# Rows of the stacked Q and K interleaved over 48 partitions, with the orders of the engines laid out anew

**Profile.** The page is one execution under the profiler, slowest core; times in us unless marked ns, Lnnn a source line. Parts: engine busy times, 40 slices in busy tenths (PEclk is TensorE's granted clock), DMA queues, the critical chain, the costliest instruction groups (busy, mean ns, idle before and its releaser), DMA issues.

```text
span 117.6 us, 2813 instructions; the slowest of 8 cores (114.1 to 117.6 us)
## 1 busy us (share of the span) xinstructions
PE 96.8 (82%) x1053; PEld 84.9 (72%) x1053; DVE 74.2 (63%) x203; ACT 60.0 (51%) x149; POOL 30.1 (26%) x77
## 2 busy tenths in 40 slices
PE   4992999899999998999898998107992289989991
PEld 4992998799898976779787976007981276978760
DVE  0226972998799786888888989404770335566641
ACT  4407723999965657875574548300681033464220
POOL 7900105437412057650730000000320000252000
PEclk9999999999999999999999999855599755555897
DMA  3989999999988862000033980999998800000011
GB/s 85 259 215 286 348 321 317 351 310 367 294 209 145 150 149 64 0 0 6 0 110 73 174 131 0 127 131 210 100 99 116 123 4 0 6 33 0 33 67 59
DMA packets 12960, 16.09 MB, mean 137 GB/s; under 512 B 4434, under 2 KB 9748, under 8 KB 12820
## 3 DMA queue, kind: packets, MB, share of 16 engines
q1 hardware_dynamic: 12948, 15.92, 59.8%
HBM read 13.62 MB, written 2.30 MB: 135 GB/s over the span
## 4 chain that ended last, share of the span: by engine, by line
PE 48%; DMA 24%; DVE 12%; SPq 7%; ACT 4%; issue 4%; DVEq 0%; ACTq 0%
DMA qk_scratch<-qk 13%; PE ps L1377 7%; PE ps L1369 7%; DMA v<-w_tok_in 6%; PE ps L1371 6%; PE ps L1370 6%; PE ps L1610 6%; DMA v<-v_scratch 4%; SPq L519 3%; SPq L550 3%; PE ps L1579 2%; PE ps L1389 2%; PE ps L1423 2%; PE ps L1567 1%; PE ps L1503 1%
## 5 line engine op out<-in xcount | busy, mean ns | idle before, releaser
L733 ACT ACTIVATE raw<-ps 46x192 f32<-46x192 f32 (+3 forms) x34 | 10.8, 355 | 26.5 <-PE ps L1371 18.6
L1369 PE MATMUL ps<-w_tok,xs 128*128 128x192 f16 (+1 forms) x66 | 16.3, 247 | 2.7 <-DVE xs L1014 2.7
L1371 PE MATMUL ps<-w_tok,xs 128*128 128x192 f16 (+1 forms) x66 | 16.2, 246 | 0.0
L1370 PE MATMUL ps<-w_tok,xs 128*128 128x192 f16 (+1 forms) x66 | 16.2, 246 | 0.0
L687 POOL TENSOR_TENSOR o<-raw,rc 46x192 f32<-46x192 f32 x10 | 5.1, 506 | 41.1 <-DVE rc L1200 40.6
L1180 DVE TENSOR_REDUCE mx<-ps 110x12 f32<-110x552 f32 x8 | 5.6, 721 | 14.4 <-PE ps L1567 14.4
L1567 PE MATMUL ps<-xs 48*46 48x46 f16 (+1 forms) x192 | 5.7, 210 | 9.7 <-DMA xs<-qk_scratch 9.6
L1567 PEld LDWEIGHTS ps<-xs 48*64 48x64 f16 (+1 forms) x192 | 5.0, 126 | 10.6 <-DMA xs<-qk_scratch 10.4
L1014 DVE TENSOR_TENSOR xs<-raw,xs 128x512 f16<-128x512 f32 (+2 forms) x18 | 10.8, 620 | 0.3 <-ACT xs L733 0.2
L733 ACT ACTIVATE xs<-raw 128x512 f16<-128x512 f32 (+1 forms) x18 | 10.2, 603 | 1.3 <-DMA raw<-x 0.9
L798 ACT ACTIVATE xn<-h,nb,rs 128x192 f32<-128x192 f32 (+3 forms) x24 | 10.3, 483 | 0.9 <-POOL nb L672 0.9
(11 more groups left out here) (147 smaller groups left out, 263.5 us busy)
## 6 DMA issues: line engine op xcount, KB each, us to landing
raw<-x SPq DMA_DIRECT2D x3, 768.0 KB, 14.1
v<-zeros_in SPq DMA_DIRECT2D x1, 1836.0 KB, 23.6
raw<-x SPq DMA_DIRECT2D x6, 256.0 KB, 9.1
late<-late_in SPq DMA_DIRECT2D x1, 1294.5 KB, 20.4
v<-w_tok_in SPq DMA_DIRECT2D x3, 384.0 KB, 7.1
xs<-qk_scratch SPq DMA_DIRECT2D x8, 103.5 KB, 5.2
early<-early_in SPq DMA_DIRECT2D x1, 800.0 KB, 10.5
o<-zeros_in SPq DMA_DIRECT2D x1, 768.0 KB, 28.6
```

The lines of the kernel that those rows point to most:

```text
L733: return nc.scalar.activation(out_, in_, ACT.Copy, scale=scale)
L1369: mm(dst, stat[0], mov[0], start=start, stop=False)
L1370: mm(dst, stat[0], mov[1], start=False, stop=False)
L1371: return mm(dst, stat[1], mov[0], start=False, stop=stop)
```

**Old kernel.**

- times of two runs: 120.24 and 132.91 us, median 126.57
- profiled execution: 119.56 us, span of its slowest core 117.6 us (cores 114.1 to 117.6)
- TensorE busy: 96.8 us, 82%
- VectorE, ScalarE, GpSimd busy: 74.2, 60.0, 30.1 us
- the transfer queue: 12,948 packets, 15.92 MB, 59.8% of 16 engines' span
- chain that ended last: TensorE 48%, transfers 24%, VectorE 12%, issue of transfers 7%

**Computes.**

```python
h = patches @ W.T + b                              # 128 clips x 46 tokens x 192, from 1440 features
h = h + causal_attention(layernorm(h))             # one head of 192, within each clip
x = layernorm(h)
logits = x @ W_gate.T + b_gate                     # 8 experts, the best 2 by softmax weight
sparse = sum over the 2 experts of weight * 2.0 * (x @ A[e].T) @ B_lora[e].T
q, k, v = split(x @ W_qkv.T + b_qkv + sparse)      # 12 heads of 16
attn = softmax(q @ k.T * 16 ** -0.5)               # 46 x 46 for each clip and head
h = h + (attn @ v) @ W_proj.T + b_proj
```

**Modification.** The scratch of Q and K holds the high and the low row of a channel next to each other. The row of dimension d and copy i in `qk3` moves from partition 16 i + d to 3 d + i; the contents of the copies are the same for Q and K each, and the matmuls read the same 48 partitions. The number of transfers and their sizes stay. On SyncE `place_v2(0)` stands before `stack_h(1)`, `qkw_h(2)` before `stack_l(1)`, `qkw_l(2)` and `stack_h(2)` before `v2w(1)`, and `store(0)` before `place_v2(2)`. The lists of the other engines and the PSUM banks (`RING`) are laid out anew, with filler matmuls at other places. The diff, with the lists of ScalarE, VectorE, GpSimd and the banks left out:

```diff
@@ -50,6 +50,7 @@
 MASKED = -1e30
 
 HEADS, HD = 12, 16
+HALF_HEADS = HEADS // 2
 N_EXP, RANK = 8, 16
 NR = N_EXP * RANK
 GA = NR + N_EXP
...
@@ -496,8 +497,8 @@
 
             def qkw_part(g, part):
 
-                sp.dma_start(scratch[part].rearrange("(c p) n -> p c n", p=P)[:, :, group_cols(g)],
-                             qk[:, part, :, group_cols(g)]).then_inc(s_qkw[part][g], 16)
+                by_chunk = scratch.rearrange("(c p) r n -> p c r n", p=P)
+                sp.dma_start(by_chunk[:, :, part, group_cols(g)], qk[:, part, :, group_cols(g)]).then_inc(s_qkw[part][g], 16)
 
             def qkw_h(g):
                 sp.wait_ge(s_qkh, 3 * g + 3)
...
@@ -507,25 +508,25 @@
                 sp.wait_ge(s_qkl, 3 * g + 3)
                 qkw_part(g, 1)
 
-            def stack_part(a, part, moves):
-
+            def stack(a, i, part, heads):
+
+                n = PT * len(BATCHES[a])
+                by_dim = scratch.rearrange("(d w) r n -> d w r n", d=HD)[:, heads, part, PT * BATCHES[a][0]:PT * BATCHES[a][0] + n]
+                rows = slice(SLOT * (a % 2) + i, SLOT * (a % 2) + 3 * HD, 3)
+                sp.dma_start(qk3[rows, a // 2, heads, 0:n], by_dim).then_inc(s_q3[a], 16)
+
+            def stack_h(a):
                 for g in range(a + 1):
-                    sp.wait_ge(s_qkw[part][g], 16)
-                n = PT * len(BATCHES[a])
-                t0 = PT * BATCHES[a][0]
-                by_dim = scratch[part].rearrange("(d w) n -> d w n", d=HD)[:, :, t0:t0 + n]
-                for i, heads in moves:
-                    rows = slice(SLOT * (a % 2) + HD * i, SLOT * (a % 2) + HD * (i + 1))
-                    sp.dma_start(qk3[rows, a // 2, heads, 0:n], by_dim[:, heads]).then_inc(s_q3[a], 16)
-
-            Q_HEADS, K_HEADS, ALL_HEADS = slice(0, HEADS), slice(HEADS, 2 * HEADS), slice(0, 2 * HEADS)
-
-            def stack_h(a):
-
-                stack_part(a, 0, ((0, ALL_HEADS), (1, K_HEADS), (2, Q_HEADS)))
+                    sp.wait_ge(s_qkw[0][g], 16)
+                stack(a, 0, 0, slice(0, 2 * HEADS))
+                stack(a, 1, 0, slice(0, HEADS))
+                stack(a, 2, 0, slice(HEADS, 2 * HEADS))
 
             def stack_l(a):
-                stack_part(a, 1, ((1, Q_HEADS), (2, K_HEADS)))
+                for g in range(a + 1):
+                    sp.wait_ge(s_qkw[1][g], 16)
+                stack(a, 1, 1, slice(HEADS, 2 * HEADS))
+                stack(a, 2, 1, slice(0, HEADS))
 
             def v2w(g):
 
...
@@ -581,18 +582,18 @@
             v2w(0)
             qkw_h(1)
             qkw_l(1)
+            place_v2(0)
             stack_h(1)
+            qkw_h(2)
             stack_l(1)
-            place_v2(0)
-            qkw_h(2)
+            qkw_l(2)
+            stack_h(2)
             v2w(1)
-            qkw_l(2)
             v2w(2)
-            stack_h(2)
             stack_l(2)
             place_v2(1)
+            store(0)
             place_v2(2)
-            store(0)
             store(1)
             store(2)
             store(3)
...
@@ -1564,7 +1565,7 @@
                 for hh in range(HEADS):
                     for b, wide in enumerate((SLOT, NT)):
                         t0 = PT * (p - BATCHES[a][0]) + NT * b
-                        last = mm(two_banks("s", p)[SLOT * b:SLOT * b + wide, hh // 6, NT * (hh % 6):NT * (hh % 6 + 1)],
+                        last = mm(two_banks("s", p)[SLOT * b:SLOT * b + wide, hh // HALF_HEADS, NT * (hh % HALF_HEADS):NT * (hh % HALF_HEADS + 1)],
                                   qk3[rows, a // 2, hh, t0:t0 + wide], qk3[rows, a // 2, HEADS + hh, t0:t0 + NT], start=True, stop=True)
                 last.then_inc(p_s, 1)
 
...
@@ -1622,87 +1623,87 @@
             tok(1, 1)
             m_()
             tok(1, 2)
-            busy("tok", 2, 22)
+            busy("tok", 2, 15)
             tok(2, 0)
             xt(0)
             tok(2, 1)
             tok(2, 2)
             tok(3, 0)
+            v_(0)
             tok(3, 1)
-            v_(0)
+            xt(1)
             tok(3, 2)
-            xt(1)
             tok(4, 0)
+            tok(4, 1)
+            g_(0)
+            v_(1)
             xt(2)
-            tok(4, 1)
             vb()
             tok(4, 2)
-            v_(1)
-            g_(0)
             xt(3)
             tok(5, 0)
             v_(2)
             tok(5, 1)
             sc(0)
+            sc(1)
+            tok(5, 2)
+            g_(1)
+            pt(0)
             xt(4)
-            sc(1)
-            g_(1)
-            tok(5, 2)
-            pt(0)
-            pt(1)
             v_(3)
             av(0)
+            pt(1)
+            sc(2)
             av(1)
-            v_(4)
-            sc(2)
             sc(3)
             xt(5)
             pt(2)
+            v_(4)
             av(2)
             g_(2)
+            pt(3)
             yt(0)
-            pt(3)
             v_(5)
+            yt(1)
             av(3)
-            busy("sc", 4, 3)
             sc(4)
-            yt(1)
             sc(5)
-            yt(2)
             ga(0)
+            qk1(0, 0)
             pt(4)
-            qk1(0, 0)
+            pt(5)
             qk1(0, 1)
             av(4)
-            pt(5)
-            yt(3)
+            av(5)
+            at(0)
+            yt(2)
             qk1(0, 2)
-            at(0)
-            av(5)
             qk2(0, 0)
             qk2(0, 1)
+            qk2(0, 2)
+            yt(3)
+            busy("yt", 4, 19)
+            yt(4)
             ga(1)
-            qk2(0, 2)
             qk1(1, 0)
             qk1(1, 1)
+            yt(5)
             qk1(1, 2)
-            yt(4)
             cv(0)
-            yt(5)
             cv(1)
             at(1)
-            busy("ga", 2, 3)
             ga(2)
             qk2(1, 0)
             qk2(1, 1)
+            qk1(2, 0)
             qk2(1, 2)
             cv(2)
-            qk1(2, 0)
             qk1(2, 1)
             cv(3)
             qk1(2, 2)
+            s_(0)
+            busy("at", 2, 3)
             at(2)
-            s_(0)
             s_(1)
             qk2(2, 0)
             qk2(2, 1)
...
@@ -1711,32 +1712,36 @@
             cv(5)
             p_(0)
             p_(1)
+            busy("pv", 0, 9)
+            pv(0)
+            pv(1)
+            busy("s", 2, 2)
             s_(2)
             s_(3)
-            pv(0)
-            pv(1)
+            busy("ot", 0, 3)
+            ot(0)
             s_(4)
-            busy("p", 2, 6)
+            busy("ot", 1, 4)
+            ot(1)
             p_(2)
+            pr(0)
+            busy("p", 3, 4)
             p_(3)
-            ot(0)
-            busy("ot", 1, 10)
-            ot(1)
+            busy("s", 5, 10)
+            s_(5)
             p_(4)
-            s_(5)
+            s_(6)
+            s_(7)
             pv(2)
-            s_(6)
-            pr(0)
             pv(3)
-            s_(7)
+            p_(5)
             pv(4)
-            p_(5)
             p_(6)
+            ot(2)
             p_(7)
-            ot(2)
             pv(5)
+            ot(3)
             pv(6)
-            ot(3)
             pr(1)
             ot(4)
             ot(5)
...
@@ -1807,7 +1812,7 @@
     nc = bacc.Bacc("TRN2", target_bir_lowering=False, num_devices=CORES)
     args = [nc.dram_tensor(name, arr.shape, F32, kind="ExternalInput").ap() for name, arr in arrays[0].items()]
     out = nc.dram_tensor("out", (TOK, D), F32, kind="ExternalOutput").ap()
-    scratch = nc.dram_tensor("qk_scratch", (2, 2 * D, TOK), F16, kind="Internal").ap()
+    scratch = nc.dram_tensor("qk_scratch", (2 * D, 2, TOK), F16, kind="Internal").ap()
     v_scratch = nc.dram_tensor("v_scratch", (TOK + V_ROWS - NT, 2 * V_RUN), F16, kind="Internal").ap()
     audio_tower(nc, *args, out, scratch, v_scratch)
     r = run_bass_kernel_spmd(nc, arrays, core_ids=list(range(CORES)))
```

More of the change, by code:

```diff
@@ L699, in _ @@
             masks()
+            ones()
+            x2_pad()
+            v2_sums()
             p1_pads()
-            x2_pad()
             clear_p2()
+            beats_()
             rstd1(0)
-            beats_()
             rstd1(1)
             rstd1(2)
-            ones()
-            v2_sums()
             rstd1(3)
@@ L711, in _ @@
             rstd1(5)
+            rstd2(0)
+            rstd2(1)
+            rstd2(2)
             h2b_(0)
             h2b_(1)
-            rstd2(0)
-            rstd2(1)
             h2b_(2)
-            rstd2(2)
             h2b_(3)
@@ L878, in _ @@
             xh(2, 1)
+            ln1(0)
             xh(2, 2)
-            ln1(0)
             xh(3, 0)
             xh(3, 1)
+            xnh(0)
             xh(3, 2)
@@ L885, in _ @@
             xh(4, 1)
-            xnh(0)
+            ln1(1)
             xh(4, 2)
@@ L889, in _ @@
             xh(5, 1)
+            xnh(1)
             xh(5, 2)
-            ln1(1)
             vc(0)
+            lateh("ga")
+            lateh("qk")
             ln1(2)
[L894 to L899, removed]
             ln1(3)
```

(125 more changed lines are left out.)

**Forecast.** The transfer queue was taken to bound the last 45 us. Gains of 2.1 (`pv` in the gap), 3 (later gaps) and 0.5 (clock), less 1 for waits and filler, gave 4.6 us: 120.2 to 115.6 us, range 111.5 to 120.0.

**Effect.** Run time went down by 4.6%.

The changed kernel takes 114.81 us (median of 13 runs, 112.24 to 122.5) against 119.92 us of the kernel before (10 runs, 118.72 to 132.91). The ratio of undisturbed runs is 0.954, with a 95% interval of 0.941 to 0.967: faster.

A forecast was written before the change was run, and what follows sets the result against it.

The forecast's parts named there:

- the transfer queue, and not TensorE, bounds the last 45 us: Last 45 us: TensorE idles 6.4 and 3.3 us for stacks, 1.6 us for V rows, all served by one queue.
- the third stack and its V rows land 3 to 4 us sooner: Group 2's scratch writes go earlier; the 8.99 us write loses about 3 us of queueing, so these land 3 to 4 us sooner.
- The scratch write that was said to lose 3 us of queueing: The write issued at 77.86, taking 8.99 us, which the third stack's low half awaits; to lose 3 us or so.
- The 3 us that were booked for gaps closed by the queue: Term of the sum: 3 us gained from the later TensorE gaps, 4.9 us in all, before 92.25 and 94.58.
- `pv(0)` and `pv(1)` run inside the gap, worth 2.1 us: These matmuls, 2.1 us between the scores of 80.21 and 83.76, move into the first gap, which still ends near 80.
- half a microsecond of clock: Term of the sum: 0.5 us gained from less time at half clock, seen in 96 to 102 us after the gaps.
- spreading sixteen rows over 48 partitions may shorten the stacks: Each stack transfer's sixteen rows are spread over 48 partitions, which may shorten it; no size given.
- The way to a slower end: `store(0)` and the V-row wait ahead of stack 1 block the queue; stacks 2 to 3 us later, 123 us; slower chance 0.09.

**Why the prediction was right, and where some of its steps were not.**

**The outcome.** Forecast was 115.6 us with 111.5 to 120.0, and faster with a chance of 0.74. Measured is 114.81 us, 0.954 of the time before (0.941 to 0.967). The gain of 4.6 us that was summed up is close to the 5.1 us between the medians and to the 4.45 us by which the median span of the cores fell (115.65 to 111.2), but its terms lie elsewhere than they were put, so that the total came out so near is in part luck.

**The main cause.** Less work is left for TensorE and those that feed it once the third stack of Q and K has come. The kernel with the new layout alone took 119.17 us; with the new lists of the engines behind the third group's projections, and the new order of the transfers, it took 114.72 us. The stretch from the third scores to the end fell by 3.4 us (23.2 to 19.8), while the third scores themselves started only 0.6 us earlier (92.3 to 91.7). It is the lists of the engines that shorten the stretch: with all of the change but the order of the transfers it took 17.9 to 18.1 us on every core. The first projection, 1.9 us at half clock in the old tail, is done before that stack arrives, the wait for V rows is down to 0.1 us (from 1.65 with the layout alone, medians of the cores after 60 us), and the granted clock in 90 to 105 us rose from 0.64 to 0.77. These three were not separated by a run of their own, but the clock is not the whole of it: on cores at the same 0.77 the old tail took 21.2 to 22.4 us (three cores of three traces) and the new one 19.3 to 20.0 (eight cores of two).

**Step: the transfer queue, and not TensorE, bounds the last 45 us.** Right up to the third stack only. TensorE stood 9.65 us for stacks after 60 us in the kernel before, and 4.3 us in the changed one, as medians of the cores. That difference of 5.3 us isn't the gain: on core 7, where it is 5.4 us, 3.2 us of it are more filler matmuls and 1.8 us are the first projection, pulled ahead, and filler shortens the tail through the clock at most. Behind the third stack 22.35 us were left, with 1.1 us of waiting for V rows, and there 2.65 of the 4.45 us were gained.

**Step: the third stack and its V rows land 3 to 4 us sooner.** This failed. The scratch write that was said to lose 3 us of queueing lost more than that: the low half of the third group took 8.99 us on one core before and at most 4.8 now. But the last two reads of that stack are now issued right behind three writes of V, where they had followed 8 us after them, and the last read took 8.29 us there instead of about 5. From the first write to scratch to the third scores it is 33.5 us before and 33.3 us after. The third scores start 1.7 us sooner (93.2 to 91.4), of which 1.5 us come from the lists of the first 60 us, on which nothing was forecast. The 3 us that were booked for gaps closed by the queue came out of the tail instead.

**Step: `pv(0)` and `pv(1)` run inside the gap, worth 2.1 us.** They do run there, at 75.5 us instead of 81.6, and only because the V rows are now issued ahead of the second stack: with the old transfer order `pv(0)` waited 5.7 us for them on one core. But the stretch they left ends with the third stack whatever TensorE does in it, so the 2.1 us are no gain by themselves. Nor did the projection need their place: in the kernel before, the transposes ahead of it were done at 88.0 us on core 7 and TensorE then stood idle for 3.3 us before the third scores. Whether the projection alone, put there, would give its part of the gain was not tried.

**Step: half a microsecond of clock.** Of the right order, and not measured by itself. With all of the change but the order of the transfers, the new tail took 18.0 us on all eight cores at a clock of 0.88 to 1.00, and with all but the layout 18.0 and 18.1 us on the two cores at 1.00; in the changed kernel it takes 19.7 at 0.77. So 1.7 us lie between 0.77 and the full clock, and they are what this kernel still leaves, not what it gained. Its own step in 90 to 105 us is from 0.66 in the kernel before to 0.77: at the same rate that is 0.8 us, an estimate from these runs. The levels agree with the Trainium skill, page "TensorE: Matmul & The Clock Gate", Part 1, which gives 1.2 GHz for a cold and 2.4 GHz for a busy engine: the rows show 0.50 in 96 to 102 us of the kernel before, behind its idle gaps, and 1.00 on the cores just named.

**Step: spreading sixteen rows over 48 partitions may shorten the stacks.** It bought no time. With the layout alone the kernel took 1.012 (0.999 to 1.025) of its time before, and the changed kernel without it 112.31 us against 113.95 with it, ratios of 0.948 and 0.959 whose intervals overlap. The Trainium skill, page "SBUF — State Buffer", section "Door 1: The DMA port swizzle", says that a transfer's bandwidth depends on how many ports its partitions reach; by its map the sixteen rows reach eight ports now and four before. The landing times show next to nothing of it: on four cores of one chip the median was 4.6 us against 4.75 with the old layout, and the slowest read 7.2 to 7.9 against 5.3 to 7.2. Against it stands the issue, 590 ns of SyncE for each stack transfer instead of 450; whether that is what made the last reads slower was not tried.

**The way to a slower end.** It was said that `store(0)`, ahead of the last placing of V rows, could block the queue. In the changed kernel it doesn't, since `pr(0)` and `fin(0)` were moved early as well: the store is issued at 91.7 us on core 7 and the last V rows from 92.3 on. With the transfer order changed alone it does, and at a higher price than the 123 us that were named: 127.72 us, and 125.41 at best. It was not the stacks that came later, as had been said (the third scores started at 90.4 us); the store went out at 103.5 us on one core, and TensorE waited 7.0 us for V rows there.

**The front.** The new lists of the first 60 us bring the first write to scratch from 59.7 to 58.2 us (57.8 on another chip). With new tails in both, the new front took 113.95 us against 114.72 with the old one, 0.8 us in the medians with overlapping intervals. Which move does it was not tried.

**What to carry to other kernels.**

Where a transfer that comes late ends the wait, ask what is left behind it, not how long the engine idles ahead of it: work moved in front of the last such transfer is gone from the end, filler in front of it gives at most a higher clock. When a slow transfer is moved ahead in one queue, look what now stands right ahead of the last transfer that is waited for, and follow that one: here one write got 4.2 us faster and the last read 3.3 us slower. An order of transfers and an order of the engines that use them are one change: here each half alone made TensorE wait for V rows, 4.9 and 6.9 us in the medians of the cores, against 1.1 before.

**What the runs showed of the hardware that was not expected.**

- The issue of a transfer took longer where its rows lie three partitions apart and its source alternates with another part: the median rose from 440 to 605 ns on core 4 (438 to 590 ns on core 7). It was 589 to 608 ns on every core of every kernel with that layout, whatever the lists, and 437 to 480 ns with the old one, but for one core at 557. Whether the destination or the source does it wasn't tried.
- The tail of the new lists took 17.9 to 18.1 us on all eight cores where the granted clock in 90 to 105 us was 0.88 to 1.00 (with the old order of the transfers), and 18.5 to 20.2 us in the changed kernel, where it was 0.67 to 0.89.
- The same kind of stack transfer took from 4.1 to 8.3 us from issue to landing on one core of the changed kernel, the longest being the last one, right behind the V writes.
